# Recurrent layers: last states kept by ScalarE, two rings of C products, softplus in dt's buffers

## What was changed

ScalarE writes the last state of a scan into `carry`, two slots late, ahead of its dA; in even items VectorE's product waits for that. VectorE's products have a ring of three, GpSimd's one of two. TensorE sums VectorE's products one slot late, as before, and GpSimd's five slots late; the counts waited for follow the new order, and the last gating of an item moves from slot 4 to slot 7 of the next. Softplus is computed in place in dt, dtu and p1, without the buffers v, e and lnp.

```diff
@@ -1592,16 +1592,18 @@
 AT_U = 45
 AT_SILU_Z = 12
 AT_XDBL, AT_XDBL_ACT = 47, 53
-AT_Y = (29, 38, 54, 4)
+AT_Y = (29, 38, 54, 7)
 AT_ONORM, AT_OCENTER, AT_OSCALE = 26, (33, 34), 44
 AT_RES, AT_RES_LAST = 47, 50
 AT_XIN = 50
 AT_LN, AT_HCENTER, AT_HSCALE = 53, (58, 59), 61
 RINGS = 4
 DA_RING = 2
+G_DVE, G_POOL = 3, 2
 
 TIMES_C_POOL = tuple(s for s in range(IC * STATE) if s * 18 // (IC * STATE) != (s + 1) * 18 // (IC * STATE))
 POOL_LAG = 3
+SUM_LAG_POOL = 5
 
 
 def slots_before(s, pool):
@@ -1610,6 +1612,37 @@
 
 
 TC_DVE, TC_POOL = slots_before(IC * STATE, False), slots_before(IC * STATE, True)
+
+
+def sum_order(s):
+
+    return (s + (SUM_LAG_POOL if s in TIMES_C_POOL else 1), s in TIMES_C_POOL)
+
+
+def sums_to(s, first=False, last=False):
+
+    at, pool = sum_order(s)
+    n = 0
+    for i in range(IC * STATE):
+        i_at, i_pool = sum_order(i)
+        n += (i_at, i_pool) <= (at, pool)
+        if not first:
+            n -= (i_at - IC * STATE, i_pool) > (at, pool)
+        if not last:
+            n += (i_at + IC * STATE, i_pool) <= (at, pool)
+    return n
+
+
+def last_summed(c):
+
+    return max(range(c * STATE, (c + 1) * STATE), key=sum_order)
+
+
+def turned_over(i, ring, count):
+
+    return i - ring if i >= ring else max(range(i % ring, count, ring)) - count
+
+
 EXP_LN = "natural_log_exp_and_others"
 
 
@@ -1729,16 +1762,14 @@
         u = sb("u", [P, 2, IC, BANK])
         sz = sb("sz", [P, 2, IC, BANK])
         xd = sb("xd", [RANK + 2 * STATE, BANK])
-        v = sb("v", [P, BANK])
-        e = sb("e", [P, BANK])
         p1 = sb("p1", [P, BANK])
         q1 = sb("q1", [P, BANK])
-        lnp = sb("lnp", [P, BANK])
         dt = sb("dt", [P, IC, BANK])
         dtu = sb("dtu", [P, IC, BANK])
         bc = sb("bc", [P, 2, STATE, BANK])
         bx = sb("bx", [P, RINGS, BANK])
-        g = sb("g", [P, RINGS, BANK])
+        g_dve = sb("g_dve", [P, G_DVE, BANK])
+        g_pool = sb("g_pool", [P, G_POOL, BANK])
         carry = sb("carry", [P, SLOTS])
         yz = sb("yz", [P, IC, BANK])
         o_sb = sb("o_sb", [P, QT, D])
@@ -1760,7 +1791,7 @@
         s_norm = [sem("h_norm"), sem("o_norm")]
         s_hcen, s_ocen = sem("h_centered"), sem("o_centered")
         s_dA, s_bx, s_scan, s_g, s_y = (sem(n) for n in ("dA", "bx", "scan", "g", "y"))
-        s_gp = sem("g_pool")
+        s_gp, s_carry = sem("g_from_pool"), sem("carried")
         s_z, s_zc, s_sz = sem("z"), sem("z_kept"), sem("sz_done")
         s_yz, s_rest = sem("y_gated"), sem("rest_done")
         s_o, s_oc, s_ochain, s_ors = (sem(n) for n in ("out", "out_kept", "ochain", "o_rstd"))
@@ -1810,6 +1841,19 @@
             if s1 in TIMES_C_POOL:
                 return hs_sb[:, slots_before(s1, True) % 2, :]
             return hs[:, slots_before(s1, False) % 2, :]
+
+        by_dve = [s for s in range(SLOTS) if s not in TIMES_C_POOL]
+        by_pool = [s for s in range(SLOTS) if s in TIMES_C_POOL]
+
+        def summed(t, s):
+            return t.n * SLOTS + sums_to(s, t.n_static == 0, t.n_static == items - 1)
+
+        def product_read(eng, t, slots, i, ring):
+
+            i = turned_over(i, ring, len(slots))
+            if i >= 0 or t.n_static != 0:
+                t = t if i >= 0 else t.plus(-1)
+                ge(eng, s_y, summed(t, slots[i]))
 
         def run(eng, body):
 
@@ -1871,8 +1915,10 @@
                         if not first_body(k):
 
                             sp.wait_ge(s_bx, k.n * SLOTS + (IC - 1) * STATE + n + 4)
-                            sp.wait_ge(s_y, k.n * SLOTS + (IC - 1) * STATE + n + 4)
                         for i in range(2):
+                            if i == 1 and not first_body(k):
+                                at = (IC - 1) * STATE + n
+                                sp.wait_ge(s_y, summed(k, max(range(at, at + 4), key=sum_order)))
                             rows_of = bc_dram[t.u, i * STATE + n:i * STATE + n + 4, :].rearrange("n t -> (n t)")
                             sp.dma_start(bc[:, i, n:n + 4, :], rows_of.unsqueeze(0).to_broadcast([P, 4 * BANK])
                                          ).then_inc(s_bc[q], 16)
@@ -1915,24 +1961,22 @@
                     if s >= POOL_LAG and scan or s < POOL_LAG and tail:
                         t, s1 = (k, s - POOL_LAG) if s >= POOL_LAG else (k.plus(-1), SLOTS + s - POOL_LAG)
                         if s1 in TIMES_C_POOL:
-                            m1 = t.n * SLOTS + s1
-                            pool.wait_ge(s_scan, m1 + 1)
-                            ge(pool, s_y, m1 - RINGS + 1)
-                            pool.tensor_tensor(g[:, s1 % RINGS, :], state(s1), bc[:, 1, s1 % STATE, :],
+                            p = slots_before(s1, True)
+                            pool.wait_ge(s_scan, t.n * SLOTS + s1 + 1)
+                            product_read(pool, t, by_pool, p, G_POOL)
+                            pool.tensor_tensor(g_pool[:, p % G_POOL, :], state(s1), bc[:, 1, s1 % STATE, :],
                                                ALU.mult).then_inc(s_gp, 1)
 
                     def rest(t, c):
                         pool.wait_ge(s_ln, t.n * IC + c + 1)
-                        pool.tensor_tensor(e[:, :], q1[:, :], e[:, :], ALU.subtract).then_inc(s_rest, 1)
+                        pool.tensor_tensor(dtu[:, c, :], q1[:, :], dtu[:, c, :], ALU.subtract).then_inc(s_rest, 1)
 
                     def make_dt(t, c):
-                        ge(pool, s_dA, (t.n - 1) * SLOTS + (c + 1) * STATE)
                         pool.wait_ge(s_rest, t.n * IC + c + 1)
                         pool.wait_ge(s_vchain, t.n * IC + c + 1)
-                        pool.tensor_tensor(dt[:, c, :], v[:, :], e[:, :], ALU.subtract).then_inc(s_dt, 1)
+                        pool.tensor_tensor(dt[:, c, :], dt[:, c, :], dtu[:, c, :], ALU.subtract).then_inc(s_dt, 1)
 
                     def make_dtu(t, c):
-                        ge(pool, s_bx, (t.n - 1) * SLOTS + (c + 1) * STATE)
                         pool.wait_ge(s_dt, t.n * IC + c + 1)
                         pool.tensor_tensor(dtu[:, c, :], dt[:, c, :], u[:, t.u, c, :], ALU.mult).then_inc(s_dtu, 1)
                     for i, step in enumerate((rest, make_dt, make_dtu)):
@@ -1967,16 +2011,17 @@
                 c, n = divmod(s1, STATE)
                 m = t.n * SLOTS + s1
                 dve.wait_ge(s_scan, m + 1)
-                if t.u == 0:
-                    nc.vector.tensor_copy(carry[:, s1:s1 + 1], state(s1)[:, BANK - 1:BANK])
                 if s1 not in TIMES_C_POOL:
-                    ge(dve, s_y, m - RINGS + 1)
-                    nc.vector.tensor_tensor(g[:, s1 % RINGS, :], state(s1), bc[:, 1, n, :], ALU.mult).then_inc(s_g, 1)
+                    if t.u == 0:
+                        dve.wait_ge(s_carry, t.j * SLOTS + s1 + 1)
+                    d = slots_before(s1, False)
+                    product_read(dve, t, by_dve, d, G_DVE)
+                    nc.vector.tensor_tensor(g_dve[:, d % G_DVE, :], state(s1), bc[:, 1, n, :], ALU.mult).then_inc(s_g, 1)
 
             def combine(t, c):
 
                 dve.wait_ge(s_sz, t.n + 1)
-                dve.wait_ge(s_y, t.n * SLOTS + (c + 1) * STATE)
+                dve.wait_ge(s_y, summed(t, last_summed(c)))
                 ge(dve, s_o, t.n * QT)
                 nc.vector.tensor_tensor(yz[:, c, :], y_ps[:, c % 2, :], sz[:, t.u, c, :], ALU.mult).then_inc(s_yz, 1)
 
@@ -1997,7 +2042,7 @@
             def softplus_sum(t, c):
 
                 dve.wait_ge(s_ln, t.n * IC + c + 1)
-                nc.vector.scalar_tensor_tensor(v[:, :], v[:, :], 0.0, lnp[:, :], ALU.max, ALU.add).then_inc(s_vchain, 1)
+                nc.vector.scalar_tensor_tensor(dt[:, c, :], dt[:, c, :], 0.0, p1[:, :], ALU.max, ALU.add).then_inc(s_vchain, 1)
 
             def body(k, ahead, head, scan, tail):
                 b, a, a2 = k.plus(-1), k.plus(1), k.plus(2)
@@ -2150,12 +2195,19 @@
                         if n == 0:
                             ge(pe, s_yz, t.n * IC + c - 1)
                             nc.tensor.matmul(y_ps[:, c % 2, :], skip[:, c, :], u[:, t.u, c, :], start=True, stop=False)
+                        if s1 not in TIMES_C_POOL:
+                            d = slots_before(s1, False)
+                            pe.wait_ge(s_g, t.n * TC_DVE + d + 1)
+                            nc.tensor.matmul(y_ps[:, c % 2, :], ident[:, :], g_dve[:, d % G_DVE, :],
+                                             start=False, stop=(s1 == last_summed(c))).then_inc(s_y, 1)
+                    if s >= SUM_LAG_POOL and scan or s < SUM_LAG_POOL and tail:
+                        lag = s - SUM_LAG_POOL
+                        t, s1 = (k, lag) if lag >= 0 else (b, SLOTS + lag)
                         if s1 in TIMES_C_POOL:
-                            pe.wait_ge(s_gp, t.n * TC_POOL + slots_before(s1 + 1, True))
-                        else:
-                            pe.wait_ge(s_g, t.n * TC_DVE + slots_before(s1 + 1, False))
```

(28 more changed lines are left out.)

## What the kernel has to compute

```python
def _mamba_layer(x, in_w, cw, cb, xp_w, dt_w, dt_b, A_log, Dskip, out_w):
    xz = jnp.einsum('btd,ed->bte', x, in_w)
    xc, z = jnp.split(xz, 2, axis=-1)
    ...
    u = jax.nn.silu(conv)
    x_dbl = jnp.einsum('btd,ed->bte', u, xp_w)
    dt, Bm, Cm = jnp.split(x_dbl, [DT_RANK, DT_RANK + D_STATE], axis=-1)
    dt = jax.nn.softplus(jnp.einsum('btr,dr->btd', dt, dt_w) + dt_b)
    A = -jnp.exp(A_log)
    def step(h, inp):
        dt_t, B_t, C_t, u_t = inp
        dA = jnp.exp(dt_t[:, :, None] * A)
        h = dA * h + (dt_t * u_t)[:, :, None] * B_t[:, None, :]
        y = jnp.einsum('bdn,bn->bd', h, C_t)
        return (h, y)
    h0 = jnp.zeros((x.shape[0], D_INNER, D_STATE), x.dtype)
    _, ys = jax.lax.scan(step, h0, ...)
    y = ys.transpose(1, 0, 2) + u * Dskip
    y = y * jax.nn.silu(z)
    return jnp.einsum('bti,oi->bto', y, out_w)
```

## The kernel as it stood

| | before |
|---|---|
| median of 3 runs | 9800.02 us (9798.58 to 9802.13) |
| profiled execution, its own time | 9793.81 us |
| span of the profile | 9791.9 us |
| VectorE busy | 8402.3 us (86%) |
| TensorE busy | 8306.5 us (85%) |
| ScalarE busy | 5594.2 us (57%) |
| GpSimd busy | 4993.0 us (51%) |
| mean granted TensorE clock | 0.934 |
| ScalarE's copy of a 128x3 edge into xc, mean of one | 0.189 us (x64) |

### One profiled run, no edit

How to read it: one execution, slowest core, us unless ns; L and a number is a source line. 1 busy time by engine, 2 the same in 40 slices (tenths; PEclk the granted TensorE clock), 3 DMA queues, 4 the chain that set the end, 5 groups by cost and what they waited for, 6 DMA issues and landing times. The chain is left out here.

```text
span 9791.9 us, 174268 instructions
## 1 busy us (share of the span) xinstructions
PE 8306.5 (85%) x48396; PEld 4746.0 (48%) x48396; DVE 8402.3 (86%) x13204; ACT 5594.2 (57%) x9153; POOL 4993.0 (51%) x4685
## 2 busy tenths in 40 slices
PE   4559999999999998499688888888688888888599
PEld 1236666767666766366333333333233333333366
DVE  3558888888888887699599999999599999999799
ACT  1237777777777775133366666666466565565233
POOL 0000000000000000188499999999599999999487
PEclk7779999999999999799899999999899999998799
DMA  5568888888888888311122211112122222211111
GB/s 179 199 223 279 281 282 280 280 282 282 280 283 281 280 281 254 101 43 42 66 77 79 79 71 63 68 77 79 54 84 88 88 88 88 81 73 73 44 43 40
DMA packets 1172883, 1448.23 MB, mean 148 GB/s; under 512 B 81370, under 2 KB 1052650, under 8 KB 1139728
## 3 DMA queue, kind: packets, MB, share of 16 engines
q1 hardware_dynamic: 1172560, 1445.22, 44.8%
HBM read 881.86 MB, written 564.60 MB: 148 GB/s over the span
## 5 line engine op out<-in xcount | busy, mean ns | idle before, releaser
L1914 POOL TENSOR_TENSOR mb_bx<-mb_dtu,mb_bc 128x512 f32<-128x512 f32 x2048 | 2662.0, 1324 | 9.8 <-DVE mb_hs L2014 9.7
L2157 PE MATMUL mb_y_ps<-mb_g,ident 128*128 128x512 f32 x4096 | 2196.5, 643 | 461.2 <-DVE mb_g L1974 237.7
L2201 ACT ACTIVATE mb_dA<-mb_dt,mb_a_neg 128x512 f32<-128x512 f32 x2048 | 1400.7, 688 | 1628.0 <-DVE mb_hs L2014 1089.8
L1350 POOL MEMSET f_magic<- 128x1 f32 x2 | 0.2, 98 | 3625.7 <-POOLq L127 3625.7
L2157 PEld LDWEIGHTS mb_y_ps<-mb_g,ident 128*128 128x128 f32 x4096 | 765.2, 199 | 1646.7 <-issue 726.3
L961 ACT ACTIVATE at_tab<-at_e_ps 128x384 f32<-128x384 f32 x2064 | 1011.9, 490 | 806.9 <-PE at_e_ps L878 805.8
L1015 DVE TENSOR_REDUCE at_nmax<-at_s_ps 128x1 f32<-128x1024 f32 x1025 | 1255.0, 1224 | 35.1
L894 PE MATMUL at_pT_ps<-ident,at_probs 128*128 128x128 f32 x8192 | 1115.7, 279 | 100.3 <-ACT at_probs L966 81.4
L966 ACT ACTIVATE at_probs<-at_s_ps,at_nmax 128x1024 f32<-128x1024 f32 x1025 | 1140.9, 1113 | 61.1 <-DVE at_nmax L1015 39.3
L894 PEld LDWEIGHTS at_pT_ps<-ident,at_probs 128*128 128x128 f32 x8192 | 894.7, 141 | 402.2 <-ACT at_probs L966 373.4
L1974 DVE TENSOR_TENSOR mb_g<-mb_hs,mb_bc 128x512 f32<-128x512 f32 x1472 | 992.8, 674 | 40.1 <-PE mb_y_ps L2157 38.7
(11 more groups left out here) (236 smaller groups left out, 14171.1 us busy)
## 6 DMA issues: line engine op xcount, KB each, us to landing
at_tables<-at_tab SPq DMA_DIRECT2D x1032, 384.0 KB, 4.0
at_skew<-at_tables SPq DMA_DIRECT2D x1030, 256.0 KB, 3.1
mb_bc<-mb_bc_rows SPq DMA_DIRECT2D x256, 1024.0 KB, 6.3
at_skew<-at_tables SPq DMA_DIRECT2D x773, 128.0 KB, 3.5
at_opnd<-at_q_st SPq DMA_DIRECT2D x130, 210.0 KB, 4.6
at_opnd<-at_kl_st SPq DMA_DIRECT2D x130, 210.0 KB, 4.8
at_opnd<-at_kr_st SPq DMA_DIRECT2D x130, 210.0 KB, 4.7
at_q_st<-st_parts SPq DMA_DIRECT2D x96, 256.0 KB
```

What stands on the lines that cost most here:

```text
L1914: pool.tensor_tensor(bx[:, s % RINGS, :], dtu[:, c, :], bc[:, 0, n, :], ALU.mult).then_inc(s_bx, 1)
L2157: nc.tensor.matmul(y_ps[:, c % 2, :], ident[:, :], g[:, s1 % RINGS, :], start=False, stop=(n == STATE - 1)).then_inc(s_y, 1)
L2201: nc.scalar.activation(dA[:, s % DA_RING, :], dt[:, c, :], ACT.Exp, scale=a_neg[:, c, n:n + 1]).then_inc(s_dA, 1)
```

## Expected

GpSimd and VectorE were taken to bind together, able to gain at most 87 and 90 us; three quarters, 66 us, rounded down to 60, gave 9800 - 60 = 9740 us, with 9680 to 9800 us for eight cases in ten.

## Timing with the edit

New time over old: 1.0083, so slower.

The changed kernel took 9875.63 us (median of 4 runs, 9869.46 to 9892.12) against 9799.3 us before: a ratio of 1.0083, interval 1.007 to 1.0096. It is slower by 76 us, outside the predicted range of 9680 to 9800 us.

What follows compares the result with a forecast made beforehand.

Steps and rivals of the forecast that it cites:

- GpSimd and VectorE bind together, near 95% busy: Between 5500 and 6000 us GpSimd was busy 477.5 and VectorE 475.0 of 500 us, TensorE 427.8; both must go faster.
- With rings of their own and five slots of lag for GpSimd's sums, most of both should go: Waits of products for sums, GpSimd's 86.9 us and VectorE's 38.7 us, were expected mostly to vanish.
- TensorE is itself held up by the products it sums at once: Given beside GpSimd's 86.9 us wait for sums in the shared ring; no size of its own.
- Gating at slot 7 and the later counts, rounded down with ScalarE: The later last gating and ScalarE's added work: reason to round the 66 us gain down to a net 60 us.
- 51 us of VectorE's issue time saved by moving the copies of the last states to ScalarE, 15 us lost there: 1,024 copies at about 0.05 us of issue leave VectorE; ScalarE's tiny activations, sometimes delaying dA or products, cost 15 us.
- The way to the other side, ScalarE late in the even items, 9894 us: State and dA late around ScalarE's long steps: 160 us lost against 66 gained; slower by over 0.2% got 0.11.

## Looking back

### Why the prediction was wrong

Some words first. A slot is one step in each engine's fixed order of work, about 2.1 us here (266.27 us for 128 of them); an item is 64 slots. The gating is VectorE's product of a chunk's finished output with the activated z. A ring is a set of buffers used in turn. A lag is the number of slots by which TensorE adds a product later than the slot that the product belongs to.

**The main cause.** The change delays TensorE's sums of GpSimd's products to five slots while giving these products a ring of only two. With the lag set back to one slot and all else of the change kept, the kernel took 9764.95 us (0.9971 of before, 0.9961 to 0.9981); as changed it took 9875.63 us (1.0083). The lag's late sums cost about 110 us, by these medians and by the ratios, and without the lag the change would have been a gain of about 0.3%.

**How it costs.** A late sum holds up three things. The first is the buffer of a product: before, with four shared buffers, GpSimd's product of slot s waited for the sum of slot s-4, which TensorE made at its slot s-3; with two buffers of its own it waits for that of about slot s-7, but made five slots late, at slot s-2. The ring that was meant to free GpSimd left it one slot less of room than it had. The second is the C rows: slot 63 is GpSimd's, its sum falls on slot 4 of the next item, and only then may the last C rows be loaded; GpSimd's bx of slot 12, the product of dtu and B that the scan reads, counts on B and C together and stood still for 52.5 us in 26 places. The third is the gating at slot 38, two slots behind the second chunk's last sum: it held up VectorE for 60.4 us. With a third buffer, B and C counted apart and that gating at slot 41, all at once and the lag still at five, the kernel took 9757.52 us (0.9976 of before), as fast as with one slot of lag.

**Why no single wait showed it.** Counting B and C apart removed the 52.5 us wait and the time did not fall (1.0096 against 1.0083): GpSimd then waited 121.9 instead of 81.2 us for sums and 52.1 instead of 23.6 us for scans. Moving the gating to slot 41 removed 54 us of VectorE's waits and changed nothing that can be told (1.0074, 1.0057 to 1.0091); VectorE then waited 27 us longer for bx, and its softplus step took 20 us longer. A third buffer alone took the ratio to 1.004 (1.0027 to 1.0052). With that buffer in, the other two edits were worth another 0.64% of the time, by the ratios.

Point by point:

- *GpSimd and VectorE bind together, near 95% busy.* It held as a reading of the kernel before, and no run picks out one of the two. Freeing GpSimd's products by a third buffer won 0.43% by the ratios; the other two edits, one for each engine, won nothing alone that can be told, and 0.64% on top of it. The idle time of GpSimd around bx, its C products and dt (135 to 238 us) rises with the span (9756 to 9881 us) over the eight kernels profiled, but so does VectorE's over the seven of them that contain the change. The Trainium skill, Perfetto Trace Analysis, section Optimization Strategy, says to look for the gaps of the most-contended engine and what releases them, and that a gap which repeats can mean too few buffers. The runs agree in part: the third buffer won half of the loss back, but VectorE's gap of 2.73 us, which repeats every two items, came from a place in the order and not from a missing buffer, as the gating's waits fell from 60.4 to 6.6 us when it was moved.
- *"With rings of their own and five slots of lag for GpSimd's sums, most of both should go."* This is the step that failed. Of the two waits for sums, GpSimd's went from 86.9 to 81.2 us and VectorE's rose from 38.7 to 54.2 us, and 52.5 us for loads and 60.4 us at the gating were added. The gain of up to 87 and 39 us that the forecast took from these two waits was not there, and new waits came in its place. The prediction counted that the rings were apart and did not count how many slots lie between a sum and the product that needs its buffer.
- *TensorE is itself held up by the products it sums at once.* This is so by the waits, but taking it away won nothing that shows: before, TensorE waited 237.7 us for VectorE's products and 221.8 us for GpSimd's; after, it waited 454.3 us for VectorE's alone. The same idle time is now put down to VectorE, and with one slot of lag (228.2 us for GpSimd's products) the kernel was fast.
- *Gating at slot 7 and the later counts, rounded down with ScalarE.* The item's last gating did no harm: it stayed at 7 in the fast kernels. The gating at 38 and the C loads behind the last sums stand nowhere in the prediction, though the diff changes what both wait for. They are costs that it put at nothing.
- *51 us of VectorE's issue time saved by moving the copies of the last states to ScalarE, 15 us lost there.* The 51 us were about right: with the copies back on VectorE its busy time rose by 58.5 us. But VectorE's product now waited 32.5 us for ScalarE's copy, and with the copies back the kernel took 9858.28 us (1.007, 1.0053 to 1.0087), so no net gain can be seen here; the intervals overlap. Whether they gain with one slot of lag was not tried.
- *The way to the other side, ScalarE late in the even items, 9894 us.* That the time came within 20 us of this number is luck. The late sums made it, and putting the copies back changed 17 us of the 76 by which the kernel got slower, with overlapping intervals.

What stays open: what the 0.3% of the kernel with one slot of lag is made of, rings apart, copies or softplus buffers; none was run alone on the kernel before. Nor is it known what TensorE's clock adds: its mean granted clock was 0.934 before and 0.929 after. By itself it does not set the order of the kernels: with third buffer, loads apart and moved gating together it was 0.932 to 0.934, below the 0.935 to 0.938 of the kernel before on the same chip, and that kernel was the faster of the two.

### What to carry to other kernels

A ring's room is not its number of buffers: count the slots from the sum (or whatever frees a buffer) to the next write of it, which is the spacing of the uses times the buffers, less the lag of the freeing step, plus the slots by which the writer itself runs late. When a consumer is put later in an in-order stream, list everything that waits on it, reloads and final reads as well as the ring, and move or decouple all of them. When taking one wait away changes nothing, look whether another wait on the same late event has grown by as much before calling it harmless.

### What the runs showed of the hardware

VectorE's softplus step got faster without a change in its work. Its operation is the same, 128x512 with two inputs in SBUF; groups by form, before and then after:

```profile
L2000 DVE SCALAR_TENSOR_TENSOR mb_v<-mb_v,mb_lnp 128x512 f32<-128x512 f32 x128 | 220.1, 1720 | 55.8 <-ACT mb_lnp L2187 55.8
```

```profile
L2045 DVE SCALAR_TENSOR_TENSOR mb_dt<-mb_dt,mb_p 128x512 f32<-128x512 f32 x128 | 162.6, 1270 | 56.4 <-ACT mb_p L2242 56.4
```

57 us of the 100 us by which VectorE's busy time fell come from this, and none of it is work. The other 43 us are of the size of the last states' copies, which left VectorE. The timelines show where the time went. Before, one softplus step starts while GpSimd has a bx under way and a C product behind it, and lasts 2.55 us; the last row is the scan behind it.

```profile
5423.03 1.26 POOL L1914 TENSOR_TENSOR mb_bx<-mb_dtu,mb_bc 128x512 f32<-128x512 f32 x1
...
5423.52 2.55 DVE L2000 SCALAR_TENSOR_TENSOR mb_v<-mb_v,mb_lnp 128x512 f32<-128x512 f32 x1
...
5424.26 1.25 POOL L1921 TENSOR_TENSOR mb_g<-mb_hs_sb,mb_bc 128x512 f32<-128x512 f32 x1
5425.99 1.22 DVE L2014 TENSOR_TENSOR_SCAN mb_hs<-mb_dA,mb_bx 128x512 f32<-128x512 f32 x1
```

After, one starts as GpSimd's product ends and GpSimd stands idle behind it, and lasts 0.68 us:

```profile
5443.61 1.26 POOL L1967 TENSOR_TENSOR mb_g_pool<-mb_hs_sb,mb_bc 128x512 f32<-128x512 f32 x1
...
5444.79 0.68 DVE L2045 SCALAR_TENSOR_TENSOR mb_dt<-mb_dt,mb_p 128x512 f32<-128x512 f32 x1
...
5445.61 1.27 POOL L1977 TENSOR_TENSOR mb_dt<-mb_dt,mb_dtu 128x512 f32<-128x512 f32 x1 [0.73 <-DVE mb_dt L2045]
```

By these rows VectorE waits until GpSimd leaves off, and the wait is booked as busy time: 2.55 us is some 0.6 us of work behind two operations of GpSimd, the second of which ends at 5425.51 us. The Trainium skill, SBUF — State Buffer, section Who interferes with whom, says that a VectorE instruction with two SBUF inputs and a GpSimd instruction that reads SBUF exclude each other; these rows agree. The new buffers are not the reason. With them the mean moved between 1171 ns, in the kernel with B and C loads counted apart, the slowest, and 1657 ns, in the fastest, with third buffer, loads apart and moved gating together. So a longer mean here is no sign of a slower kernel. In the main it goes with less idle time of GpSimd, though not in every kernel: it was 1425 ns with the gating at slot 41 and 1385 ns with the third buffer alone, where GpSimd had less idle time (170 against 203 us).

A last state's copy took VectorE about 0.14 us, and the next operation started 0.05 us after the copy's start; the same by ScalarE took 0.167 us from PSUM (736 of them) and 0.2 us from SBUF (288).
